# Style stage: reciprocals by ScalarE's queue, and the root of the variance as a power on GpSimd

### Which function is being tuned?

```python
attn = softmax(einsum('bhqd,bhdk->bhqk', q * scale, k))     # masked
mean = einsum('bhqk,bhkd->bhqd', attn, v)
ex2  = einsum('bhqk,bhkd->bhqd', attn, v * v)
std  = sqrt(relu(ex2 - mean * mean))
out  = (masked_instance_norm(x) * std + mean) * mask
```

### What does the change do?

The DMA of the reciprocals goes from SyncE's queue to ScalarE's, written in another order of rows, so that two readings instead of four spread it over the partitions. ScalarE issues the write in slot 4 and the readings in slot 5; after the last item they come behind the sums of `x`. The square root of the clipped variance, with the reload of ScalarE's table behind it, goes away; GpSimd raises the variance to the power 0.5 just ahead of putting the result together.

```diff
-                def place_recips(b):          # sync
-                    ...
-                    sp.dma_start(recip_rows, newton[::8, :]).then_inc(recips_written, DMA)
-                    sp.wait_ge(recips_written, n_written)
-                    for g in range(GROUPS):
-                        row = 64 * (g % 2)
-                        src = recip_rows.rearrange("(h x) t -> h x t", h=4)[:, g:g + 1, :]
-                        sp.dma_start(recip_b[row:row + 64, g // 2, :], src.to_broadcast([4, D, T])
-                                     ).then_inc(recips_placed, DMA)
+                nc.gpsimd.memset(half[:, :], 0.5).then_inc(ident_made, 1)
+                def root(b):                  # gpsimd
+                    pool.wait_ge(clipped, b + 1)
+                    flat = work[:, :, :].rearrange("p c t -> p (c t)")
+                    nc.gpsimd.tensor_tensor(flat, flat, half[:, 0:1].to_broadcast([P, CT * T]), ALU.pow
+                                            ).then_inc(rooted, 1)
...
                     if not first:
+                        root(b - 1)
                         put_together(b - 1)
...
+                def write_recips(b, first=False):   # scalar
+                    act.wait_ge(recips_made, b + 1)
+                    if not first:
+                        act.wait_ge(recips_placed, CT * DMA * b)
+                    nc.scalar.dma_start(recip_rows.rearrange("(g h) t -> h g t", h=4), newton[::8, :]
+                                        ).then_inc(recips_written, DMA)
+
+                def place_recips(b):
+
+                    act.wait_ge(recips_written, DMA * (b + 1))
+                    for c in range(CT):
+                        nc.scalar.dma_start(
+                            recip_b[:, c, :],
+                            recip_rows[8 * c:8 * c + 8, :].unsqueeze(1).to_broadcast([8, D, T])
+                            ).then_inc(recips_placed, DMA)
...
-                def root(b):
-                    act.wait_ge(clipped, b + 1)
-                    nc.scalar.activation(work[:, :, :], work[:, :, :], ACT.Sqrt).then_inc(rooted, 1)
-                    nc.scalar.preload_act_table_set(EXP_AND_LN)
...
+                            if s == 4:
+                                write_recips(b - 1, second)
+                            if s == 5:
+                                place_recips(b - 1)
...
-                            if s == 11:
-                                root(b - 1)
```

More of the change, by code:

```diff
@@ L1364, in style_phase @@
         neg_half = sb("neg_half", [P, CT])
+        half = sb("half", [P, 1])
         xc = sb("xc", [P, 2, CT, T])
@@ L1528, in move_moments @@
                                      ).then_inc(moments_moved[g % 2], DMA)
-                def place_recips(b):
[L1532 to L1538, removed]
-                    sp.dma_start(recip_rows, newton[::8, :]).then_inc(recips_written, DMA)
-                    sp.wait_ge(recips_written, n_written)
-                    for g in range(GROUPS):
-                        row = 64 * (g % 2)
-                        src = recip_rows.rearrange("(h x) t -> h x t", h=4)[:, g:g + 1, :]
-                        sp.dma_start(recip_b[row:row + 64, g // 2, :], src.to_broadcast([4, D, T])
-                                     ).then_inc(recips_placed, DMA)
                 def load_final(b):
@@ L1592, in step @@
                             place_rows(b, par, 0, kind)
-                    if late:
-                        place_recips(b - 1)
                     if not pre:
@@ L1627, in _ @@
                 move_moments(B - 1, 3)
-                place_recips(B - 1)
                 store(B - 1)
@@ L1640, in _ @@
                 nc.gpsimd.memset(neg_half[:, :], -0.5).then_inc(ident_made, 1)
-                pool.wait_ge(ident_made, 2)
+                nc.gpsimd.memset(half[:, :], 0.5).then_inc(ident_made, 1)
+                pool.wait_ge(ident_made, 3)
                 nc.gpsimd.affine_select(out=ident[:, :], in_=ident[:, :], compare_op=ALU.not_equal,
@@ L1653, in round_xc @@
                         pool.wait_ge(turn_filled, n_turns)
-                    pool.wait_ge(ident_made, 3)
+                    pool.wait_ge(ident_made, 4)
                     nc.gpsimd.tensor_scalar(xc_hi[:, i, :, :], xc[:, i, :, :], 1.0, 0.0,
@@ L1735, in _ @@
                 instance_stats(B - 1)
+                root(B - 1)
                 put_together(B - 1)
@@ L1849, in _ @@
                     sums(B - 1, n)
+                write_recips(B - 1)
+                place_recips(B - 1)
                 square_mean(B - 1)
-                root(B - 1)
             @block.vector
@@ L1947, in scale @@
                             dve.wait_ge(moments_moved[i], 2 * MOVES * DMA * (b + 1))
-                        dve.wait_ge(recips_placed, GROUPS * DMA * (b + 1))
+                        dve.wait_ge(recips_placed, CT * DMA * (b + 1))
                         if not first:
@@ L1993, in _ @@
                 key_mask(0, True)
-                dve.wait_ge(ident_made, 3)
+                dve.wait_ge(ident_made, 4)
                 nc.vector.tensor_reduce(minus_odd[:, :], ident[0:2 * HT, 1:2 * HT:2], axis=AX.X,
@@ L2159, in _ @@
                 pe.wait_ge(w_lo_made, 2)
-                pe.wait_ge(ident_made, 3)
+                pe.wait_ge(ident_made, 4)
                 pe.wait_ge(ones_made, 2 + GROUPS)
```

### Where does the old version spend its time?

One profiled execution on the slowest core, in us unless ns is written; L12 is line 12 of the kernel. 1 busy time (PEld: TensorE's weight loads), 2 busy tenths in 40 slices (PEclk: granted clock), 3 DMA queues, 4 the chain that ended last, 5 costly groups with the idle time before them and its releaser, 6 DMA issues. The chain is left out here.

```text
span 1929.9 us, 32750 instructions
## 1 busy us (share of the span) xinstructions
PE 1626.5 (84%) x11072; PEld 1114.8 (58%) x11072; DVE 1161.1 (60%) x2295; ACT 968.0 (50%) x2059; POOL 327.9 (17%) x338
## 2 busy tenths in 40 slices
PE   5888888888888888589999999359988888989882
PEld 4777777767777777468888889233332322323320
DVE  5777777778777777732222221266776767677641
ACT  3666666666666666731121111005656655566673
POOL 3011111111111111122222221000121211302111
PEclk9999999999999999889999999669999999999986
DMA  6344444545444444520100000445555544455401
GB/s 202 71 99 100 101 101 106 164 111 131 116 115 116 115 114 105 174 93 30 38 33 33 33 23 23 117 107 144 110 133 137 142 124 131 129 139 132 112 30 57
DMA packets 139773, 197.29 MB, mean 102 GB/s; under 512 B 20509, under 2 KB 72357, under 8 KB 139653
## 3 DMA queue, kind: packets, MB, share of 16 engines
q1 hardware_dynamic: 136548, 185.25, 37.1%
q0 software_dynamic: 3104, 10.49, 1.8%
HBM read 93.75 MB, written 42.73 MB: 71 GB/s over the span
## 5 line engine op out<-in xcount | busy, mean ns | idle before, releaser
L1895 DVE TENSOR_REDUCE style_mx<-style_ps_a 128x2 f32<-128x1024 f32 x256 | 309.7, 1222 | 104.7 <-PE style_ps_a L2106 103.7
L1759 ACT ACTIVATE style_probs<-style_ps_s 128x1024 f32<-128x1024 f32 x256 | 261.5, 1022 | 164.0 <-PE style_ps_s L2130 162.8
L455 ACT ACTIVATE attn_sc<-attn_sc,attn_neg_max 128x256 f32<-128x256 f32 x512 | 254.2, 501 | 79.4 <-DVE attn_neg_max L613 78.1
L613 DVE CUSTOM_DVE_ANT_0 attn_sc<-attn_sc,attn_mask_add 128x256 f32<-128x256 f32 x512 | 209.9, 465 | 18.4 <-DVE attn_sc L602 0.2
L1166 DVE TENSOR_TENSOR mlp_g_lo<-mlp_g,mlp_g_hi 128x512 fp32r<-128x512 f32 x64 | 50.5, 789 | 277.8 <-POOL mlp_g_hi L1063 277.8
L465 ACT ACTIVATE attn_probs_t<-attn_ps_t 128x1024 f32<-128x1024 f32 x128 | 130.7, 1021 | 155.7 <-PE attn_ps_t L822 155.4
L602 DVE TENSOR_TENSOR attn_sc<-attn_ps_s,attn_mask_mul 128x1024 f32<-128x1024 f32 x128 | 155.5, 1215 | 82.6 <-PE attn_ps_s L810 60.0
L1119 ACT ACTIVATE mlp_g<-mlp_ps_h,mlp_b_col 128x256 f32<-128x256 f32 x128 | 53.7, 471 | 298.2 <-PE mlp_ps_h L1223 298.2
L2130 PEld LDWEIGHTS style_ps_s<-style_q_stack,style_k_stack 51*128 51x128 f32 x512 | 49.9, 191 | 263.1 <-ACT style_probs L1759 187.1
L2130 PE MATMUL style_ps_s<-style_q_stack,style_k_stack 51*128 51x512 f32 x512 | 134.4, 521 | 56.5 <-DMA style_q_stack<-style_max_rows 27.2
L822 PE MATMUL attn_ps_t<-attn_ident,attn_sc 128*128 128x128 f32 x1024 | 138.4, 280 | 18.5 <-ACT attn_probs_t L465 18.5
(11 more groups left out here) (175 smaller groups left out, 3466.1 us busy)
## 6 DMA issues: line engine op xcount, KB each, us to landing
attn_q_stack<-attn_qk_hi SPq DMA_DIRECT2D x256, 64.0 KB, 2.1
style_qk_rows<-style_qk_hi SPq DMA_DIRECT2D x32, 512.0 KB, 3.0
attn_k_stack<-attn_qk_hi SPq DMA_DIRECT2D x240, 64.0 KB, 2.0
style_q_stack<-style_qk_rows SPq DMA_DIRECT2D x32, 384.0 KB, 6.9
style_k_stack<-style_qk_rows SPq DMA_DIRECT2D x32, 384.0 KB, 9.2
attn_q_stack<-attn_qk_lo SPq DMA_DIRECT2D x128, 64.0 KB, 2.0
x<-attn_x_res SPq DMA_DIRECT2D x16, 512.0 KB, 3.1
style_qk_rows<-style_qk_lo SPq DMA_DIRECT2D x32, 256.0 KB, 3.5
```

Source lines behind the costliest of these rows:

```text
L455: nc.scalar.activation(sc[:, u % NS, h, t, :], sc[:, u % NS, h, t, :], ACT.Exp, bias=neg_max[:, u % NS, h, t:t + 1], scale=-1.0, accum_out ...
L613: nc.vector.tensor_tensor_reduce(out=sc[:, s, h, t, :], in0=sc[:, s, h, t, :], in1=mask_add[:, t, :], scale=-1.0, scalar=3e38, op0=ALU.add ...
L1759: nc.scalar.activation(probs[:, hg % 2, 2 * m:2 * m + 2, i, :], ps_s[:, :, :], ACT.Exp, scale=SCALE).then_inc(exped, 1)
L1895: nc.vector.tensor_reduce(mx[:, 2 * (m % 2) + i, m // 2 % 4::4], ps_a[:, half_of(b, key), :, :], axis=AX.X, op=ALU.max).then_inc(turn_read, 1)
```

### How long did it take before?

| What | Value |
|---|---|
| time, median of 3 runs | 1940.36 us (1939.75 to 1941.71) |
| the profiled execution's own time | 1931.72 us |
| its span | 1929.9 us |
| busy: PE, DVE, ACT, POOL | 84%, 60%, 50%, 17% |
| VectorE's variance subtraction, one per item | 8 times, first start 1421.1 us, last 1917.9 us |
| GpSimd's other operations of 128x1024 in a step | 2379 ns (keep), 2351 and 2909 ns (put together), 1893 ns (square), 2 x 1086 ns (round) |

### Did it help?

The edit cost 61.7% of the run time.

The kernel with the change took 3134.44 us (median of 4 runs, 3132.82 to 3137.67) against 1940.05 us before on the same chip: 1.6166 times as long, 95% interval 1.6132 to 1.6201. That is 1194 us slower, and outside the predicted range of 1922 to 2700 us. The span of the profiled execution was 3130.7 us.

The account below looks back on a forecast made before the run. The style loop was taken as paced by TensorE and ScalarE in turns, with GpSimd's power deciding: 95 + 22 + 5 + 31, in all +153, less 20, about +135 us, so 2075 us, range 1922 to 2700 us.

Parts of the forecast that it names:

- The length of the power: GpSimd's power at 128x1024, in order after the clip in slot 11: estimated 32 us, the term that decides.
- What each us of it costs: Style loop: a 32 us power delays each of five steps by 19 us, +95; the last steps and end add more.
- the squared values: Last step: its squared values stand behind the power on GpSimd and add 5 us.
- the reload of `x`: Last step: the reload of x, bound to the store before, adds some 22 us.
- the end: Very end of the kernel: the root, now a power on GpSimd, adds 31 us.
- eight terms in all: Delays from the power: five steps +95 us together, reload of x 22, squared values 5, root at the end 31.
- the prediction's own sum: Whole kernel: +153 us from the power's delays, less 20 from the root removed, about +135, so 2075 us.
- The room before the rounding: Four slots of about 4.4 us up to slot 15, less some 8 us of operations: about 10 us, with buffering perhaps 13.
- the case in which the kernel was to be faster: Power under 13 us: only the 20 us gain and a tail some 10 us longer remain, about 1928 us; chance 0.22.
- The reciprocals: Transfers moved to ScalarE's queue cost a few issues; fewer readings shorten the 6.78 us end wait by 1 or 2 us.

### Why was the prediction wrong?

The main cause is the length of one instruction. The square root of 128x1024 values as a power on GpSimd takes 163.2 us; on ScalarE it took 1.06 us, with two table loads of 1.28 us beside it. With the root put back on ScalarE and the rest of the change kept, the kernel took 1894.79 us in place of 3134.44: the power costs 1240 us, all of the loss and more, since the other half of the change gains 46 us.

- **The length of the power: mis-sized, 32 us predicted, 163.2 us measured.** The prediction had two bounds from the power at 128x2, which takes 0.49 us longer than a plain operation: some 250 us if all of that goes by the element, ten to twenty times less if it is mostly a pipeline filling. It took a value near the lower one, and no row spoke for it. With the power made of the first 64 or 256 columns only, the others left as they were, it takes 10.52 and 41.13 us, and the kernels 1906.21 and 2152.85 us; of all 1024 columns it takes 163.23 us. From 64 to 256 columns that is 30.6 / 192 = 0.159 us a column, with 0.3 us fixed; for the two columns of the small power this gives about 0.64 us, where 0.71 was in the trace before. So of the 0.49 us that the small power takes longer, about 0.32 was already price by the element. The reading in proportion would have been one and a half times too long, the one chosen was five times too short. The range didn't hold the prediction's own bound either: 2700 us is, by its own sum, a power of about 110 us.

- **What each us of it costs: right.** The prediction had the power delay five steps through GpSimd's order, because a rounding that VectorE needs stands behind it, and then the last steps through the squared values, the reload of `x` and the end: eight terms in all. From 64 to 256 columns the time rises by 246.6 us for 30.6 us of power, and from 256 to 1024 by 981.6 us for 122.1: 8.06 and 8.04 us for each us, and there are eight powers. From 256 to 1024 columns each of the eight stretches (from one power to the next, and from the last to the end) grows by 119 to 127 us. This leaves next to nothing for TensorE's granted clock, though its mean falls from 0.89 to 0.77 of full speed between these two kernels. With 163.2 us in place of 32 in all eight terms, each growing us for us, the prediction's own sum gives 2075 + 8 x 131.2 = 3125 us, and 3134 was measured: the length is the step that failed.

- **The room before the rounding: 13 us predicted, about 8 measured.** The powers of 64 and 256 columns left VectorE waiting 3.0 and 33.4 us a step for the rounding, so 7.5 and 7.7 us found room. (The prediction reckoned four slots of 4.4 us, an average that takes in the shorter stretch behind the last step; the six steps alone give 75.0 / 16 = 4.7 us a slot.) So the case in which the kernel was to be faster also lacked its reason: a power of 10.5 us, under the 13, brought six steps 3.5 us in all against the root on ScalarE, where 3 us a step were to come back, and the stretch behind them lost 12.9 us. That kernel is faster than the one before (1906.21 us, 1928 forecast for this case) only by the reciprocals.

- **The reciprocals: called small, they are worth 46 us.** The prediction counted one or two us at the end, and a few issues. With the root on ScalarE and only the reciprocals changed, the kernel took 0.9754 times the time before (0.9738 to 0.9771). Their four readings had stood on the same queue just ahead of the row of maxima, which TensorE waits for: its write took 6.45 us with them in front, and 1.83 us without. The traces show some 25 us of the gain in that wait; the rest was not traced.

- **That the rest of the sum comes out so near is in part luck.** By the measured line a power of 32 us gives 1906.2 + 8.05 x (32 - 10.5) = 2079 us, and 2075 was predicted. The 46 us of the reciprocals that weren't counted stand against rooms taken too wide: 13 us in place of 7.6 before the rounding is 27 us in five steps, and for the squared values the prediction counted 5 us, where by these rows a power of 32 us makes that step about 16 us longer (an estimate: from the sixth power to the seventh it is 84.5 us with powers of 41.1 us, so some 75.4 with 32, and 59.5 from root to root with the root on ScalarE).

- **What the prediction didn't see: VectorE held by the power.** In the step before the last, the doubling of 128x64 maxima takes 155.25 us, and it needs nothing that GpSimd makes. The timeline of the kernel with the change:

```profile
2547.16 163.23 POOL L1687 TENSOR_TENSOR style_work<-style_work,style_half 128x1024 f32<-128x1024 f32 x1 [8.67 <-DVE style_work L1983]
2555.18 155.25 DVE L1910 TENSOR_SCALAR style_mx<-style_mx 128x64 f32<-128x64 f32 x1
2629.45 80.98 DVE L1885 TENSOR_TENSOR style_vv<-style_ps_a,style_bv_row 128x512 f32<-128x512 f32 x1
2710.53 2.35 POOL L1693 TENSOR_TENSOR style_xf<-style_xf,style_work 128x1024 f32<-128x1024 f32 x1
```

It looks like the cause of the loss, and it isn't. Made in sixteen pieces, the power held nothing (the doubling took 0.2 us at most, VectorE's busy time fell from 2081 to 1157 us), and the kernel took 3161.48 us: the waits for GpSimd's order, 160 us in each of five steps, came in the place of the holds. The hold is one of two ways in which the same length reaches VectorE, a few slots apart.

The page "SBUF — State Buffer" of the Trainium skill, section "Who interferes with whom", says that a VectorE instruction with two SBUF inputs contends with a GpSimd instruction that reads SBUF, and that in a 2-port mode VectorE contends with GpSimd, the second to issue being fully blocked while the first lasts. The trace agrees for the doubling beside the whole power (155.25 us, to its end), if the doubling runs in such a mode, which no trace shows. For the subtraction, which has two SBUF inputs, it agrees in the kernel before, where a subtraction begun inside GpSimd's multiplication ended 1.08 us behind it, and only in part beside the whole power, where it was let go half-way. It doesn't agree for the powers of 64 and 256 columns, beside which the subtraction took 1.22 us and the doubling 0.2 us.

### What carries over to other kernels?

Before an operation goes to an engine that is idle, price it at its own size: a row of it at two columns minus a plain operation's row, taken in proportion, is the figure to plan with until a larger row says otherwise; the range has to reach that far. Then ask how often a cycle is waited for; here each us was paid eight times, since GpSimd works in order and other engines' operands stand behind it, and an idle share of 83% was no room at all beyond about 8 us a step. And look at what a transfer stands in front of on its queue: here the half of the change that seemed a detail was worth 46 us by itself.

### What did the runs show of the hardware?

- A power on GpSimd takes 0.159 us a column of 128 float32 values (163.23 us for 1024), where a multiplication takes 2.35 us for 1024.
- A power of 1024 columns held VectorE's subtraction of two SBUF tensors until half-way (from 1875.18 to 1955.69 us, the power from 1872.28 to 2035.51) and its doubling from SBUF to SBUF until its end. Powers of 64 and 256 columns held neither. Why the width decides was not tried.
- A short hold was there already in the kernel before, and it went both ways: a subtraction that began inside GpSimd's multiplication took 2.15 us in place of 1.22 and ended 1.08 us after the multiplication did, and GpSimd's next operation, which met it, took 3.24 us in place of 2.36 (start us, us):

```profile
1657.63 2.35 POOL L1705 TENSOR_TENSOR style_xf<-style_xf,style_work 128x1024 f32<-128x1024 f32 x1 [9.17 <-ACT style_work L1801]
1658.91 2.15 DVE L1857 TENSOR_TENSOR style_xc_lo<-style_xc,style_xc_hi 128x1024 fp32r<-128x1024 f32 x1
1660.07 3.24 POOL L1708 TENSOR_TENSOR style_xf<-style_xf,style_mean 128x1024 f32<-128x1024 f32 x1
```

- VectorE's maxima, which read PSUM, went on at 1.23 us each beside the long power.
